# First attention layer: values as plain float32 products on halves and quarters of the array, issued behind the scores in even steps

### Which function is being tuned?

```python
def _L0_xattn_ref(x, context, Wq, Wk, Wv, Wo, bo):
    HEADS = 16; DIM_HEAD = 64
    q = (x @ Wq).reshape(B, Nq, h, dh)
    k = (context @ Wk).reshape(B, Nk, h, dh)
    v = (context @ Wv).reshape(B, Nk, h, dh)
    scores = jnp.einsum('bqhd,bkhd->bhqk', q, k) * scale
    attn = jax.nn.softmax(scores, axis=-1)
    out = jnp.einsum('bhqk,bkhd->bqhd', attn, v).reshape(B, Nq, h * dh)
    return out @ Wo + bo

x = x + jnp.tanh(g_xattn[0]) * _L0_xattn_ref(_layernorm(x), ctx_768, ...)
x = x + jnp.tanh(g_ffn[0])   * _L0_ffn_ref(_layernorm(x), ...)      # top-2 of 8 experts
x = x + jnp.tanh(g_xattn[1]) * _L1_xattn_ref(_layernorm(x), ctx_768, ...)
x = x + jnp.tanh(g_ffn[1])   * _L1_ffn_ref(_layernorm(x), ...)
```

### Which lines change?

In the first layer the values V and the transposed probabilities are kept once, as float32, and no high part and rest are made of them. `pe_group_values` does a whole group: for each chunk and each of its two heads one float32 matmul of 128 rows by 64 columns of the array for the first 128 keys, then one of 64 rows by 64 columns for the rest of the keys. Both chunks of a group stand in banks 5 and 6 (`o0_ps`). It runs in even steps only, directly behind the next step's scores, and the transposes of these steps go to their end; odd steps have no values. ScalarE copies the group's output to SBUF (`o0T`) as float32, and VectorE makes from that copy both the rounded high part and the rest that the output projection takes. On ScalarE the output's copy now comes first in an even step, ahead of the exponentials, and the copy of the transposed probabilities last. The normalised rows have two buffers, for even and odd steps. When the values are prepared, their banks are emptied by ScalarE and VectorE in turns, and fewer pads are zeroed. The second layer keeps its order. `pe_pair_probsT` gets one wait more ahead of its fifth transpose in even steps, as bank 5 is shared, and the output projection's waits are finer.

```diff
-        p0T_high, p0T_low, o0T_high = split_parts(P0_AT, p0T_high=[P, 2, 5, PAIR], p0T_low=[P, 2, 5, PAIR],
-                                                  o0T_high=[P, NC, PAIR])
-        V0 = ((V0_high0, V0_low0), (V0_high1, V0_low1))
+        o0T_high, = split_parts(P0_AT + 20 * PAIR, o0T_high=[P, NC, PAIR])
+        V0 = (V0_first, V0_second)
...
+        reg_a.at = P0_AT
+        p0T = reg_a.part(10 * PAIR, "p (q m n) -> p q m n", q=2, m=5)
+        reg_a.at += 3 * DC
+        o0T = reg_a.part(2 * PAIR, "p (u n) -> p u n", u=2)
+        normed_odd = reg_a.part(640)
+        assert reg_a.at <= P0_AT + 20 * PAIR
...
-        normed = reg_a.part(640)
+        normed_even = reg_a.part(640)
...
+        o0_ps = banks[:, 5:7, P:P + PAIR]
...
         def kv_bank(n):
 
             return banks[:, n % 4] if n < NC else banks[:, 4 + (n - NC) % 3]
+
+        def values_by(n):
+
+            return "kv_high" if (n - NC) % 2 == 0 else "kv_sb"
+
+        def values_count(n):
+            return NC + (n - NC) // 2 + 1
+
+        def copy_values(copy, n):
+
+            kind, b, half = kv_units()[n]
+            bank, into = kv_bank(n), V0[b].bitcast(F32)
+            if kind == "v":
+                return copy(whole_values(into, half), bank.rearrange("p (c i n) -> p c i n", c=4, i=2))
...
-                    for j in range(4):
-                        last = dve.tensor_tensor(rest_values(low, half, j), rest_bank(bank, j),
-                                                 rest_values(high, half, j).bitcast(F32), ALU.subtract)
+                    continue
                 last.then_inc(sem("kv_sb"), 1)
 
         def act_kv(act, L, units):
             for n in units:
...
                     last = act.activation(head_keys(a, 1), keys_of(bank, 1), ACT.Copy, scale=L.scale)
-                elif kind == "v":
-                    last = act.copy(whole_values(V0[a][0], half), bank.rearrange("p (c i n) -> p c i n", c=4, i=2))
                 else:
-                    for j in range(4):
-                        last = act.copy(rest_values(V0[a][0], half, j), rest_bank(bank, j))
+                    last = copy_values(act.copy, n)
                 last.then_inc(sem("kv_high"), 1)
...
-        def pe_pair_probsT(pe, L, n):
-            row = normed if L is L0 else probs_row[:, n % 2]
+        def pe_pair_probsT(pe, L, n, groups_copied=None):
+            row = (normed_even, normed_odd)[n % 2] if L is L0 else probs_row[:, n % 2]
             for m in range(5):
+                if m == 4 and groups_copied is not None:
+                    pe.wait_ge(sem("o0_copied"), groups_copied)
                 mm = pe.transpose(probsT_ps[:, m * P:(m + 1) * P], row[:, m * P:(m + 1) * P], ident[:])
             mm.then_inc(sem("pt_ps"), 1)
 
+        def pe_group_values(pe, g, b):
+
+            V = V0[b].bitcast(F32)
+            for u in range(2):
+                for i in range(2):
+                    pe.matmul(o0_ps[64 * i:64 * i + 64, u, :], V[:, 2 * g + u, 128 * i:128 * i + 64], p0T[:, g % 2, 2 * u + i, :],
+                              start=True, stop=False)
+            for i in range(2):
+                for u in range(2):
+                    rows = slice(64 * u, 64 * u + 64)
+                    mm = pe.matmul(o0_ps[64 * i:64 * i + 64, u, :], V[rows, 2 * g + u, 192 + 64 * i:256 + 64 * i],
+                                   p0T[rows, g % 2, 4, :], start=False, stop=True)
+            mm.then_inc(sem("o2_ps"), 1)
+
         def pe_pair_pv(pe, L, g, u, b):
 
             c = 2 * g + u
-            p_high, p_low = pT_parts[L.index]
             for i in range(3):
-                if L is L0:
-                    m = 2 * u + i if i < 2 else 4
-                    cols = slice(64 * i, 64 * i + P) if i < 2 else slice(192, 192 + P)
-                    left = V0[b][0][:, c, cols], V0[b][1][:, c, cols]
-                else:
-                    m = 3 * u + i if i < 2 else 2
-                    left = V_high[:, c, i, :], V_low[:, c, i, :]
-                mm = pe_split(pe, o_ps[:, u * PAIR:(u + 1) * PAIR], left, (p_high[:, g % 2, m, :], p_low[:, g % 2, m, :]),
-                              i == 0, i == 2)
+                m = 3 * u + i if i < 2 else 2
+                mm = pe_split(pe, o_ps[:, u * PAIR:(u + 1) * PAIR], (V_high[:, c, i, :], V_low[:, c, i, :]),
+                              (pT_high[:, g % 2, m, :], pT_low[:, g % 2, m, :]), i == 0, i == 2)
             if u == 1:
                 mm.then_inc(sem("o2_ps"), 1)
...
             (o_high, o_low), (W_high, W_low) = oT_parts[L.index], Wo_parts[L.index]
             rows = slice(r * P, (r + 1) * P)
             for c in chunks:
-                if c == NC - 2:
+                if L is L0 and r == 0 and c % 2 == 0:
+                    pe.wait_ge(sem("o2_sb"), groups_done - (NC - 2 - c) // 2)
+                if L is L1 and c == NC - 2:
                     pe.wait_ge(sem("o2_sb"), L.groups + groups_done)
                 mm = pe_split(pe, bank[:, 0:D], (o_high[:, c, rows], o_low[:, c, rows]), (W_high[:, c, :], W_low[:, c, :]),
                               c == 0, c == NC - 1)
+            if L is L0 and r == 1 and c == 3:
+                mm.then_inc(sem("o0_read"), 1)
             if c == NC - 1:
                 mm.then_inc(sem("y_ps"), 1)
...
 
                 def values(n):
                     s = 8 * i + n
+                    if L is L0:
+                        if n % 2 == 0 and not (first and n in (0, 2)):
+                            pe.wait_ge(sem(probs_turned), s - 1)
+                            if not (first and n == 4):
+                                pe.wait_ge(sem("o0_copied"), group + n // 2 - 2)
+                            pe_group_values(pe, (n // 2 - 2) % 4, before if n < 3 else batch)
+                        return
                     if n % 2 == 1 and not (first and n == 1):
-                        pe.wait_ge(sem("pt2_low"), s0 + s - 1)
+                        pe.wait_ge(sem(probs_turned), s - 1)
                         if not (first and n == 3):
                             pe.wait_ge(sem("o2_sb"), group + n // 2 - 1)
...
                         pe_pair_pv(pe, L, (n // 2 - 2) % 4, 1, before if n < 3 else batch)
 
                 next_scores(0)
-                transposes(0)
+                if L is L0:
+                    values(0)
+                else:
+                    transposes(0)
                 pe.wait_ge(sem("q2_sb"), g0 + 4 * i + 2)
                 pe_pair_q(pe, L, 2)
-                values(0)
...
                 dve.reciprocal(recip[:, n % 2, 0:L.hs], sums[:, n % 2, 0:L.hs]).then_inc(sem("recip_ready"), 1)
 
             def probsT_rest(n, s):
-                high, low = pT_parts[L.index]
+                if L is L0:
+                    return
                 dve.wait_ge(sem("pt2_high"), s0 + s + 1)
                 at = slice(n % 2 * P, (n % 2 + 1) * P)
-                dve.tensor_tensor(low[:, n // 2 % 2, :, at], probsT_ps[:, 0:640].rearrange("p (m n) -> p m n", m=5),
-                                  high[:, n // 2 % 2, :, at].bitcast(F32), ALU.subtract).then_inc(sem("pt2_low"), 1)
+                dve.tensor_tensor(pT_low[:, n // 2 % 2, :, at], probsT_ps[:, 0:640].rearrange("p (m n) -> p m n", m=5),
+                                  pT_high[:, n // 2 % 2, :, at].bitcast(F32), ALU.subtract).then_inc(sem("pt2_low"), 1)
 
             def o_rest(g, group):
                 high, low = oT_parts[L.index]
                 part = slice(2 * g, 2 * g + 2)
+                if L is L0:
+                    dve.wait_ge(sem("o0_copied"), group + 1)
+                    dve.tensor_copy(high[:, part, :], o0T).then_inc(sem("o2_high"), 1)
                 dve.wait_ge(sem("o2_high"), g0 + group + 1)
-                dve.tensor_tensor(low[:, part, :], o_ps.rearrange("p (u n) -> p u n", u=2),
+                dve.tensor_tensor(low[:, part, :], o0T if L is L0 else o_ps.rearrange("p (u n) -> p u n", u=2),
                                   high[:, part, :].bitcast(F32), ALU.subtract).then_inc(sem("o2_sb"), 1)
 
...
                     if n % 2 == 0 and not (first and n in (0, 2)):
+                        if L is L0 and n == 4 and not first:
+                            dve.wait_ge(sem("o0_read"), i)
                         o_rest((n // 2 - 2) % 4, 4 * i + n // 2 - 2)
                     if L is L0 and batch == 1 and not isinstance(i, int) and n in (2, 4, 6):
...
             def probsT_high(n, s):
                 act.wait_ge(sem("pt_ps"), s0 + s + 1)
                 at = slice(n % 2 * P, (n % 2 + 1) * P)
-                act.copy(pT_parts[L.index][0][:, n // 2 % 2, :, at], probsT_ps[:, 0:640].rearrange("p (m n) -> p m n", m=5))\
+                act.copy((p0T if L is L0 else pT_high)[:, n // 2 % 2, :, at], probsT_ps[:, 0:640].rearrange("p (m n) -> p m n", m=5))\
                     .then_inc(sem("pt2_high"), 1)
 
             def o_high(g, group):
                 act.wait_ge(sem("o2_ps"), g0 + group + 1)
+                if L is L0:
```

(120 more changed lines are left out.)

3 lines of the change are left out of this document (1 added, 2 removed).

### What does the profiler show before the change?

The page is one execution under the profiler, slowest core; times in us unless marked ns, Lnnn a source line. Parts: engine busy times, 40 slices in busy tenths (PEclk is TensorE's granted clock), DMA queues, the critical chain, the costliest instruction groups (busy, mean ns, idle before and its releaser), DMA issues.

```text
span 925.3 us, 20373 instructions
## 1 busy us (share of the span) xinstructions
PE 882.1 (95%) x6837; PEld 800.3 (86%) x6838; DVE 563.1 (61%) x1331; ACT 519.3 (56%) x1466; POOL 373.7 (40%) x530
## 2 busy tenths in 40 slices
PE   6989999999999999999999987999999999999996
PEld 4579999998898769999999986999999999987653
DVE  4665565556665774443444447877777776666466
ACT  5676776677775344334443462655655555552565
POOL 3173443444343143545455551534434443443000
PEclk9999999999999899999999997999999999999998
DMA  9000000330001557777777813000000000000002
GB/s 266 3 1 2 1 1 1 123 95 1 0 1 50 168 198 245 265 236 253 253 254 255 241 68 94 24 24 13 12 23 11 12 1 1 2 1 1 1 1 91
DMA packets 36674, 76.19 MB, mean 82 GB/s; under 512 B 4941, under 2 KB 22721, under 8 KB 36481
## 3 DMA queue, kind: packets, MB, share of 16 engines
q1 hardware_dynamic: 32865, 65.11, 21.8%
q0 software_dynamic: 3744, 10.23, 3.3%
HBM read 66.02 MB, written 9.31 MB: 81 GB/s over the span
## 4 chain that ended last, share of the span: by engine, by line
PE 87%; DVE 5%; DMA 3%; ACT 2%; issue 2%; POOL 1%; SPq 0%; DVEq 0%; POOLq 0%
PE banks L535 16%; PE banks L537 15%; PE banks L536 15%; PE banks L1530 14%; PE banks L573 8%; PE banks L563 5%; PE banks L427 3%; PE banks L1815 2%; PE banks L504 1%; PE banks L1826 1%; PE banks L1820 1%; PE banks L1808 1%; DMA region_a<-in_L_ffn_b 1%; PE banks L500 1%; PE banks L542 1%
## 5 line engine op out<-in xcount | busy, mean ns | idle before, releaser
L1084 ACT ACTIVATE region_a<-banks,negmax 128x154 f32<-128x154 f32 (+1 forms) x384 | 161.7, 434 | 29.1 <-DVE negmax L877 27.8
L1530 PE MATMUL banks<-region_b,region_a 128*128 128x128 f32 x1248 | 146.5, 276 | 1.2 <-ACT region_b L1566 1.2
L1530 PEld LDWEIGHTS banks<-region_b,region_a 128*128 128x128 f32 x1248 | 142.7, 192 | 2.1 <-ACT region_b L1566 0.9
L1230 POOL TENSOR_TENSOR region_a<-region_a,recip 128x640 f32<-128x640 f32 x64 | 80.3, 1255 | 136.1 <-DVE recip L881 136.1
L1193 POOL TENSOR_TENSOR region_a<-region_a,recip 128x512 f32<-128x512 f32 x64 | 66.7, 1042 | 138.6 <-DVE recip L881 99.5
L877 DVE TENSOR_REDUCE negmax<-banks 128x4 f32<-128x616 f32 (+1 forms) x128 | 100.5, 785 | 28.8 <-PE banks L563 15.5
L1621 DVE SCALAR_TENSOR_TENSOR region_b<-banks,region_a,region_b 128x128 f32<-128x128 f32 x156 | 43.9, 345 | 106.1 <-PE banks L1530 99.5
L573 PE MATMUL banks<-ident,region_a 128*128 128x128 f32 x640 | 94.0, 277 | 3.9 <-DVE pT_low L887 1.6
L573 PEld LDWEIGHTS banks<-ident,region_a 128*128 128x128 f32 x640 | 72.2, 140 | 14.1 <-issue 9.8
L535 PE MATMUL banks<-xT_high,Wq_high 128*128 128x256 f32 x256 | 78.3, 306 | 2.9 <-DVE xT_low L869 2.0
L1066 ACT CAST pT_high<-banks 128x640 fp32r<-128x640 f32 x64 | 44.4, 694 | 64.1 <-PE banks L573 64.1
(11 more groups left out here) (294 smaller groups left out, 2542.2 us busy)
## 6 DMA issues: line engine op xcount, KB each, us to landing
region_a<-in_L_ffn_W SPq DMA_DIRECT2D x39, 1024.0 KB
W<-in_L_ffn_W SPq DMA_DIRECT2D x1, 4096.0 KB, 15.1
W<-y_rows SPq DMA_DIRECT2D x16, 256.0 KB, 2.8
out<-x SPq DMA_DIRECT2D x8, 256.0 KB, 2.2
x<-in_x SPq DMA_DIRECT2D x1, 1536.0 KB, 13.3
region_b<-in_L_xattn_Wq SPq DMA_DIRECT2D x1, 1024.0 KB, 9.4
region_b<-in_L_xattn_Wo SPq DMA_DIRECT2D x1, 1024.0 KB, 14.1
xn_rows<-region_b SPq DMA_DIRECT2D x1, 1024.0 KB, 4.8
```

The costliest lines, as they stand in the source:

```text
L1084: e = act.activation(into, source, ACT.Exp, bias=negmax[:, n % 2, u:u + 1], accum_out=sums[:, n % 2, u:u + 1])
L1230: pool.tensor_tensor(probs1[:, n % 2], probs1[:, n % 2], rc, ALU.mult).then_inc(sem("p_norm"), 1)
L1530: mm = pe.matmul(banks[:, 2 * r + part, m * P:(m + 1) * P], W1[r][:, k, cols], xgT[:, r, k, :], start=(k == 0), stop=(k == DK - 1))
```

### How fast was the old version?

| | |
|---|---|
| time, median of 3 runs | 928.72 us (927.98 to 929.9) |
| the profiled execution | 927.16 us, its span 925.3 us, mean granted clock 0.988 |
| TensorE matmul busy | 882.1 us, 95% of the span |
| VectorE / ScalarE / GpSimd busy | 563.1 / 519.3 / 373.7 us |
| chain that ended last, by engine | PE 87%, DVE 5%, DMA 3%, ACT 2% |
| exponentials (L1084), both layers | 161.7 us busy on ScalarE |
| high part of transposed probabilities, first layer (L1066) | 64 copies of 698 ns on ScalarE |
| its rest (L887) | 64 subtractions of 822 ns on VectorE |

### Faster or slower?

Change in run time: +0.82%.

The changed kernel takes 936.05 us (median, 932.7 to 941.59), the kernel before 928.94 us beside it. The ratio is 1.0082, 95% interval 1.0057 to 1.0106: 0.8% slower, about 7.6 us. The profiled execution took 938.56 us, its span 936.8 us.

What follows compares the result with a forecast made beforehand. TensorE's stream was taken as the bound: per group 2.16 - 0.90 - (0.45 to 0.90) - 0.4 us, over 32 groups 13 us gained to 2 lost, likely 10, plus 1 to 2 elsewhere; predicted 917 us, range 899 to 934.

Steps and rivals of the forecast that it cites:

- TensorE is the limit before the change: Around the change, between 58 and 290 us, TensorE bounds the kernel: busy 229.33 of 232 us, ScalarE 165.80, VectorE 138.97.
- The values' price: First layer's values per two-chunk group: 2.16 us of split matmuls removed; float32 halves 0.90, quarters 0.45 to 0.90 added.
- two more changes of the array's layout: Added to TensorE's stream in each group of two chunks: 0.15 to 0.20 us each, about 0.4 us.
- The strongest danger that was named: Column halves don't overlap in the values: 3.1 us a group, 0.94 more, about 959 us; slower overall had chance 0.20.
- The likely case: In the first layer's values, the quarters run mostly together, which saves 10 us.
- The 1 to 2 us for less work on the other engines: Dropped subtraction, second buffer of normalised rows and shorter values' preparation take waits off non-limiting engines: 1 to 2 us.
- With 66 us free I expect few new waits: ScalarE keeps its work but copies outputs ahead of the exponentials; its 66 us free should leave few new waits.

### Why was the prediction wrong?

Foreseen were 917 us (899 to 934) and a faster kernel; 936.05 us and 0.8% slower were measured. The main cause: the change does take about 2 us of work per pair off TensorE, but it puts TensorE's instructions that need a fresh result of ScalarE or VectorE right behind the ones that start it, and the waits are larger than the gain. In one pair of the changed kernel TensorE works for 30.46 of 33.00 us; before it worked for 32.30 of 32.30. A stretch of 13.7 us at half clock behind the last of these waits adds to the loss in the profiled execution. With two sets of scores (0.72 us each) issued ahead of the two worst of these waits, and nothing else changed, the pair took 31.5 us and the kernel 922.24 us, 0.6% faster than before the change. That is still above the 917 us foreseen, though inside the range.

Point by point:

- **TensorE is the limit before the change: right.** It was busy for 229.33 of 232 us there. Leaving out half of the first layer's exponentials in the kernel before left the time the same (ratio 0.9991, 0.9976 to 1.0007).
- **The values' price: right, and a little pessimistic.** The forecast said 0.90 us for the halves, 0.45 to 0.90 for the quarters and 0.4 for two more changes of the array's layout, 1.75 to 2.2 us a group. The trace has 1.01 and 0.59 us, with all of the changes in it, and 0.32 us for the first split matmul behind: 1.8 us, where 2.16 stood. Eight records of 0.225 us would take 1.8 us one after the other; on column halves they take 1.01 and on quarters 0.59, so halves run nearly two at a time and quarters more than two. The Trainium skill's page "TensorEngine Tiling (Array Packing)", section "Tiling Modes", says that different tiles of the array can work at once; the trace agrees for halves by columns and for quarters in plain float32, which the trace before had shown for row halves alone. The strongest danger that was named, column halves that don't overlap, didn't come. The likely case saved 10 us over 8 pairs, 1.25 us a pair; TensorE's work fell by 1.84.
- **The 1 to 2 us for less work on the other engines: not seen.** VectorE had 35.9 us and ScalarE 11.0 us less work, and both kernels start their first x transposes at 57.3 us. No run measures this term alone.
- **"With 66 us free I expect few new waits": wrong, and this is the step that failed.** The forecast put the new waits at next to nothing because ScalarE had 66 us without work. ScalarE's busy share was read (165.80 of 232 us) where the distance between an instruction and the one that needs its result had to be read. Before, TensorE had a projection (1.44 us) and half of a group's values (1.1 us) between two sets of transposes and ahead of the pair's x transposes. Now an even step's transposes are its last work, and the next ones go to the same PSUM banks, which ScalarE must first copy out (0.70 us). Where scores stand between, this copy is in most steps just about covered (0.15 us of waiting is left), in one step 0.46 us is left. In the eighth step no scores stand between, and there the copy itself stood behind 1.6 us of exponentials and a query copy: 1.2 us of waiting. The x transposes lost the half group that hid the residual sum, which VectorE makes just before them: 0.6 us. All idle time together is 2.54 us a pair against 1.84 us of work saved.
- **What didn't cure the waits: ScalarE's order, its load, the old placement.** With ScalarE's copy moved ahead of the exponentials the wait for the copy fell from 1.6 to 0.9 us a pair and the wait for the residual sum rose from 0.6 to 0.9; the kernel took 933.84 us, 13.7 us at half clock in its profiled execution among them. With transposes and values in their old places, ScalarE's old order, and the new form kept it took 936.63 us; there the output's copy, its two parts on VectorE, the next maximum and the next exponentials made the chain. With half of the exponentials left out the changed kernel took 924.83 us and a pair still 32.4 us. In all three TensorE's work was 30.5 to 31.1 us a pair. The Trainium skill's page "TensorEngine Tiling (Array Packing)", section "Performance Considerations", says that tiling makes TensorE faster but not the emptying of PSUM, which may become the bottleneck. The trace agrees in part: ScalarE's copy out of PSUM is on the chain, but with ScalarE busy for 22.22 of 33.00 us it is the copy's place in the order that costs, and not its throughput.
- **The half clock, not in the forecast.** In the profiled execution of the changed kernel TensorE was granted 0.50 to 0.51 of its clock, 1.2 GHz of 2.4, from about 295 us on for 13.7 us, behind an idle stretch of 1.74 us; the kernel before had the full clock there. At most half of 13.7 us, 6.8 us, is lost by it. With that idle stretch filled with seven matmuls of ones the half clock there was gone and the kernel took 932.69 us, 3.3 us less by the ratios (0.4 to 6 by their intervals). But the kernel with scores ahead of the waits has the same idle stretch of 1.74 us and kept the full clock in its profiled execution, and filling the stretch there gave nothing (924.07 against 922.24 us). And with ScalarE's copy ahead of the exponentials 13.7 us of half clock came behind two shorter waits, of 0.87 and 1.23 us. So an idle stretch of 1.74 us is neither enough by itself nor needed. That the half clock is a part of the loss is shown; what decides when it comes is open.

The sum for the profiled executions: 3.9 us behind at the last x transposes of the first layer, up to 6.8 us at half clock, 10.7 of the 11.5 us between the spans. For the medians, 7.6 us apart, the kernel with the last wait filled gives a split: without the half clock near 295 us, but with all the other waits, it is 0.47% slower than the kernel before (0.27 to 0.66), some 4.4 us, and the half clock makes the other 3.3. That split is rough, since the granted clock differs from execution to execution (mean 0.977 to 0.989 over the eight, 941.59 us at the lowest and 932.7 us at the highest).

The 14 us between 936.05 and 922.24 us are not all waits either. In the profiled executions the kernel with scores ahead of the waits starts the transposes behind the 1.74 us wait 9.07 us earlier, and up to 6.8 us are the half clock that it didn't have: 15.9 of the 16.1 us between these two spans.

### What carries over to other kernels?

Work taken off the limiting engine is only worth what the waits behind it leave: for each instruction of that engine list what it needs and how much independent work stands between, and look at whether the change takes that cover away. A busy share of 70% on a helper engine says nothing on this. When a wait appears, put independent work of the limiting engine in front of it first (here two sets of scores, some 9 us by the end of the first layer); moving the helper's own order took 0.7 us off one wait and put 0.3 on another.

### What did the runs show of the hardware?

- Plain float32 matmuls on two column halves of the array overlap, and more so on quarters: eight records of 256 columns took 1.01 us, and 0.59 us on quarters, against 3.60 us for eight records of 512 columns on the full width.
- Going back to the full array has a price: the first full split matmul behind the quarters took 0.32 us instead of 0.12. Going from scores to halves and from halves to quarters cost less by an estimate: eight records of 0.225 us, two at a time, make 0.90 us, and the chain has 1.01; four at a time they make 0.45, and the chain has 0.59. So 0.11 and 0.14 us at most are left for the change and for what doesn't overlap. No run measures these changes alone.
- An idle stretch of TensorE of 1.74 us was followed by 13.7 us at half clock in one profiled execution and by none in another kernel's, where the same stretch stood 9 us earlier in the program's time. In a third, 13.7 us at half clock followed two waits of 0.87 and 1.23 us. Near 49 us, 1.90 us without work were followed by 3.4 us at half clock, where the kernel before had 1.01 us without work and kept the full clock.
